# Another order of ScalarE's and VectorE's work in the filling of a five-convolution pipeline

**Trace summary.** How to read it: one execution, slowest core, us unless ns; L and a number is a source line. 1 busy time by engine, 2 the same in 40 slices (tenths; PEclk the granted TensorE clock), 3 DMA queues, 4 the chain that set the end, 5 groups by cost and what they waited for, 6 DMA issues and landing times.

```text
span 472.0 us, 16850 instructions; the slowest of 8 cores (469.6 to 472.0 us)
## 1 busy us (share of the span) xinstructions
PE 422.7 (90%) x7624; PEld 164.8 (35%) x7624; DVE 281.6 (60%) x514; ACT 306.6 (65%) x469; POOL 75.8 (16%) x154
## 2 busy tenths in 40 slices
PE   0037679799999999999999999999999999999995
PEld 0012223233343334333344333333433334343351
DVE  3996717695677493949485667749393614142524
ACT  6995697998295876768593949587666253334520
POOL 0001022212230004120401033000412040112010
PEclk9999599999999999999999999999999999999999
DMA  8741210000706052331506060605020110202104
GB/s 209 248 132 47 91 46 3 1 3 3 179 5 180 3 99 85 70 113 46 138 21 163 1 181 3 178 5 132 30 90 3 46 48 21 73 10 83 65 30 179
DMA packets 15623, 36.17 MB, mean 77 GB/s; under 512 B 2240, under 2 KB 3008, under 8 KB 15552
## 3 DMA queue, kind: packets, MB, share of 16 engines
q1 hardware_dynamic: 15552, 35.10, 25.6%
HBM read 18.31 MB, written 16.78 MB: 74 GB/s over the span
## 4 chain that ended last, share of the span: by engine, by line
PE 87%; ACT 6%; DVE 2%; issue 2%; DMA 1%; POOL 1%; SPq 0%; ACTq 0%; DVEq 0%; POOLq 0%
PE psum L330 51%; PE psum L348 32%; PE psum L311 4%; ACT sgn L435 1%; ACT low L439 1%; ACT t L472 1%; ACT dist L449 1%; DMA x_in<-in_x 1%; ACT mag L431 1%; DVE o L649 1%; ACT t L484 0%; POOL t L745 0%; DVE t L623 0%; DVE mag L584 0%; DVE big L581 0%
## 5 line engine op out<-in xcount | busy, mean ns | idle before, releaser
L330 PE MATMUL psum<-t,w 64*64 64x512 f32 (+1 forms) x2112 | 234.6, 588 | 1.0 <-POOL t L745 1.0
L348 PE MATMUL psum<-t,w 32*32 32x512 f32 (+2 forms) x4224 | 152.7, 598 | 15.6 <-ACT t L472 6.6
L484 ACT ACTIVATE t<-psum,b 128x2048 f32<-128x2048 f32 (+35 forms) x50 | 53.3, 1098 | 129.4 <-PE psum L330 70.2
L330 PEld LDWEIGHTS psum<-t,w 64*64 64x64 f32 x2112 | 77.6, 133 | 153.4 <-issue 148.9
L348 PEld LDWEIGHTS psum<-t,w 32*32 32x32 f32 x4224 | 68.0, 104 | 88.9 <-issue 63.1
L504 ACT ACTIVATE hid<-logs,ml,norm 128x64 f32<-128x64 f32 (+31 forms) x256 | 89.4, 446 | 5.7 <-PE psum L330 5.7
L719 POOL TENSOR_SCALAR t<-t,cst 128x4 f32<-128x4 f32 (+2 forms) x100 | 34.8, 372 | 291.2 <-ACT t L484 220.6
L649 DVE SCALAR_TENSOR_TENSOR o<-psum,b_out,t 128x256 f32<-128x256 f32 (+31 forms) x126 | 51.4, 480 | 34.1 <-PE psum L330 18.9
L633 DVE SCALAR_TENSOR_TENSOR t<-psum,b,t 128x512 f32<-128x512 f32 x64 | 43.6, 743 | 30.2 <-PE psum L330 15.6
L623 DVE TENSOR_SCALAR t<-psum,b 128x1024 f32<-128x1024 f32 (+17 forms) x25 | 22.2, 912 | 64.5 <-PE psum L330 36.8
L449 ACT ACTIVATE dist<-exps,middle 128x1032 uint16<-128x1032 uint16 (+2 forms) x35 | 38.2, 1092 | 3.0 <-DVE exps L569 3.0
(11 more groups left out here) (40 smaller groups left out, 142.1 us busy)
## 6 DMA issues: line engine op xcount, KB each, us to landing
out<-o SPq DMA_DIRECT2D x64, 256.0 KB, 4.3
x_in<-in_x SPq DMA_DIRECT2D x28, 516.0 KB, 6.6
x_in<-in_x SPq DMA_DIRECT2D x6, 387.0 KB, 6.3
w<-in_w SPq DMA_DIRECT2D x4, 192.0 KB, 7.5
raw<-in_w SPq DMA_DIRECT2D x1, 192.0 KB, 2.5
cst<-in_const SPq DMA_DIRECT2D x1, 130.5 KB, 5.2
scl<-in_scalars SPq DMA_DIRECT2D x1, 1.5 KB, 5.1
ml<-in_mlp SPq DMA_DIRECT2D x1, 1.5 KB, 5.0
```

The lines of the kernel that those rows point to most:

```text
L330: mm = pe.matmul(put[HALF * z:HALF * (z + 1), 2 * band + p, lo:lo + n], big_w[lanes, band, dx], cols(src, lanes, 2 * band + z), start=begi ...
L348: mm = pe.matmul(put[at:at + QUAD, 2 * band + p, lo:lo + n], small_w[lanes, band, dx], cols(src, lanes, 2 * band + z), start=begin and dx ...
L484: a = act.activation(t[l][:, slots, PITCH + at:PITCH + at + m], banks(l, i)[:, slots, off:off + m], ACT.Relu, bias=b[:, l:l + 1])
```

**Starting point.**

| | before |
|---|---|
| median time, us | 474.17 |
| profiled execution: time, us | 473.82 |
| span of its slowest core, us | 472.0 |
| busy TensorE / ScalarE / VectorE / GpSimd, us | 422.7 / 306.6 / 281.6 / 75.8 |
| TensorE busy in 0:20, 20:40, 40:60, 60:80, 80:100 us | 0.28, 8.60, 13.36, 17.48, 16.78 |
| TensorE busy in 100:440, 440:472 us | 340.0, 26.2 |
| granted TensorE clock in 30:40, 40:50, 50:60, 60:70 us | 1.00, 0.84, 0.65, 1.00 |
| ScalarE per half of 1032: mag, sgn, low, dist, mean us | 1.02, 1.01, 1.01, 1.09 |
| VectorE per half of 1032: front (0.50, 0.43, 0.67), back (0.42, then 4 of 0.66 to 0.70), us | 1.6, 3.3 |

**Computes.**

```python
# x: (32, 16, 256, 256) float32; all convolutions 3x3, 16 channels to 16, "same" padding
# layer 0: x and W are rounded to posit(8, 1) first
ax = jnp.clip(jnp.abs(x), minpos, maxpos)
e_tot = jnp.floor(jnp.log2(ax)); k = jnp.floor(e_tot / 2)
rlen = jnp.where(k >= 0, k + 2.0, -k + 1.0)
fbits = jnp.maximum(8 - 1.0 - rlen - 1, 0.0)
scale = jnp.exp2(e_tot); step = jnp.exp2(fbits)
q = sign(x) * clip((1.0 + jnp.round((ax / scale - 1.0) * step) / step) * scale, minpos, maxpos)
x = conv(q(x), q(W)) + b
# layers 1 and 2, each
x = conv(relu(conv(x, w1) + b1), w2) + b2 + x
# layer 3: a bias by row and column distance, through an MLP of 32 hidden units
nd = log(|c * rel| + 1) / (log(|c * pos| + 1) + EPS)        # rel = tril(i - j)
x = x + (relu(nd[..., None] * W1[0] + b1) @ W2 + b2)
```

**Patch.** It rewrites the order of calls in the filling on three engines; the regular loop for `s >= 4` stays. On ScalarE the first three operations of a unit (`take`) and its distance become separate items, and the distance is placed later or earlier by itself; `distance(0)` comes before the first half of x; read-outs of layer 0 (`evacuate_aligned`) stand directly behind the distance or read-out before them. On VectorE the weights are rounded (`back(0, ...)`) before `front(1)`; rounding (`round_half`) and fronts become separate items, with fronts before residuals. On the DMA queue `load` comes ahead of two of the stores of a stage.

```diff
@@ -268,12 +268,12 @@
 
             for s in range(LAST + 2):
 
+                load(2 * s + 8)
                 store(s - 4, 0)
                 store(s - 4, 1)
-                load(2 * s + 8)
+                load(2 * s + 9)
                 store(s - 4, 2)
                 store(s - 4, 3)
-                load(2 * s + 9)
             store(CHUNKS - 1, 0)
             store(CHUNKS - 1, 1)
             store(CHUNKS - 1, 2)
@@ -449,11 +449,15 @@
                 act.activation(dist[:, u % 2, 0:n], exps[:, u % 2, 0:n], ACT.Abs, scale=0.5, bias=middle[:]
                                ).then_inc(dist_ready, 1)
 
+            def take(u):
+
+                if u > len(PARTS):
+                    return
+                act.wait_ge(x_landed[(u - 1) % XBUFS], 16 * ((u - 1) // XBUFS + 1))
+                sign_and_magnitude(u)
+
             def take_half(k):
-
-                if k < len(PARTS):
-                    act.wait_ge(x_landed[k % XBUFS], 16 * (k // XBUFS + 1))
-                    sign_and_magnitude(k + 1)
+                take(k + 1)
                 if k <= len(PARTS):
                     distance(k)
 
@@ -508,44 +512,63 @@
             act.wait_ge(w0_landed, 16)
             sign_and_magnitude(0)
             act.wait_ge(middle_ready, 1)
-            take_x(0)
+            distance(0)
+            take(1)
+            distance(1)
+            take(2)
+            take(3)
+            distance(2)
+            take(4)
+            distance(3)
             act.wait_ge(consts_landed, 64)
             act.activation(flat[:], ml[:, 1:2], ACT.Relu).then_inc(flat_ready, 1)
-            take_x(1)
-            take_x(2)
-
-            take_half(6)
-            act.wait_ge(consts_landed, 64)
+            distance(4)
+
+
+            take(5)
+            take(6)
+            distance(5)
             evacuate_aligned(0)
-            take_half(7)
+            take(7)
+            distance(6)
+            distance(7)
+            take(8)
             evacuate_shifted(1, 0)
-            take_half(8)
             evacuate_aligned(1)
+            distance(8)
             act.activation(absc[:, 0:1], scl[:, 0:1], ACT.Abs).then_inc(ln_step, 1)
             act.activation(absc[:, 1:2], scl[:, 1:2], ACT.Abs, scale=scl[:, 2:3]).then_inc(ln_step, 1)
-            take_half(9)
+            take(9)
             evacuate_shifted(1, 1)
-            take_half(10)
+            distance(9)
             evacuate_aligned(2)
+            take(10)
+            distance(10)
+            take(11)
             act.wait_ge(ln_step, 1)
             act.wait_ge(rel_step, 3)
             act.activation(logs[:], logs[:], ACT.Ln, scale=absc[:, 0:1], bias=cst[:, C_ONE:C_ONE + 1]).then_inc(logs_ready, 1)
             act.wait_ge(norm_step, 1)
             act.activation(norm[:, 1, :], norm[:, 0, :], ACT.Ln, scale=absc[:, 0:1],
                            bias=cst[:, C_ONE:C_ONE + 1]).then_inc(ln_step, 1)
-            take_half(11)
             evacuate_shifted(1, 2)
-            take_half(12)
+            take(12)
             evacuate_shifted(3, 0)
+            distance(11)
             evacuate_aligned(3)
+            distance(12)
             hidden(0)
-            take_half(13)
+            take(13)
             evacuate_shifted(1, 3)
-            take_half(14)
+            distance(13)
             evacuate_shifted(3, 1)
+            take(14)
             evacuate_aligned(4)
-            take_half(15)
+            distance(14)
+            take(15)
             hidden(1)
+            take(16)
+            distance(15)
             for s in range(4, LAST):
                 evacuate_shifted(1, s)
                 evacuate_shifted(3, s - 2)
@@ -595,11 +618,7 @@
                     last = dve.tensor_tensor(twice, a[:, :, n // 2 - k:], c[:, :, n // 2 - k:], ALU.mult)
                 last.then_inc(q_ready, 1)
 
-            def posit_half(k):
-                if k >= len(PARTS):
-                    return
-
-                front(k + 2)
+            def round_half(k):
                 v, h = PARTS[k]
                 r0, r1 = JOBS[v]
                 at = 0 if v == 0 else r0 % RING_Q + 1
@@ -610,9 +629,11 @@
                 back(k + 1, q[:, slots, at * PITCH:(at + r1 - r0) * PITCH],
                      q[:, slots, 0:2 * PITCH] if r1 % RING_Q == 1 else None)
 
-            def posit_of(v):
-                posit_half(2 * v)
-                posit_half(2 * v + 1)
+            def posit_half(k):
+                if k >= len(PARTS):
+                    return
+                front(k + 2)
+                round_half(k)
 
             def evacuate_band1(i):
 
@@ -652,42 +673,65 @@
                     a.then_inc(read_out[4], 1)
 
             front(0)
+            back(0, wq[:], None)
             front(1)
-            back(0, wq[:], None)
-            posit_of(0)
-            posit_of(1)
-            dve.wait_ge(ramp_ready, 1)
+            round_half(0)
+            front(2)
+            front(3)
+            round_half(1)
+            front(4)
+            round_half(2)
+            round_half(3)
+            front(5)
+            front(6)
             dve.wait_ge(consts_landed, 64)
-            for band in range(BANDS):
-                dve.tensor_scalar(logs[:, band, :], ramp[:], 1.0 if band else -1.0, cst[:, C_REL + band:C_REL + band + 1],
-                                  ALU.mult, ALU.add).then_inc(rel_step, 1)
             dve.tensor_tensor(b_out[:, 0:1], b[:, 4:5], ml[:, 2:3], ALU.add).then_inc(b_out_step, 1)
             dve.wait_ge(b_out_step, 1)
             dve.wait_ge(flat_done, 1)
             dve.tensor_tensor(b_out[:, 1:2], b_out[:, 0:1], psum[:, 1, 0, 0:1], ALU.add).then_inc(b_out_step, 1)
+            round_half(4)
+            front(7)
+            round_half(5)
+            round_half(6)
+            front(8)
+            round_half(7)
+            front(9)
+            dve.wait_ge(ramp_ready, 1)
+            for band in range(BANDS):
+                dve.tensor_scalar(logs[:, band, :], ramp[:], 1.0 if band else -1.0, cst[:, C_REL + band:C_REL + band + 1],
+                                  ALU.mult, ALU.add).then_inc(rel_step, 1)
             dve.wait_ge(rel_step, 2)
             dve.tensor_scalar(logs[:], logs[:], 0.0, None, ALU.max).then_inc(rel_step, 1)
-            posit_of(2)
-            posit_of(3)
             dve.wait_ge(ln_step, 2)
             dve.tensor_scalar(norm[:, 0, :], cst[:, C_ROW:C_END], absc[:, 1:2], None, ALU.max
                               ).then_inc(norm_step, 1)
-            posit_half(8)
+            round_half(8)
+            front(10)
             residual(0)
-            posit_half(9)
+            round_half(9)
+            front(11)
+            evacuate_band1(0)
+            front(12)
             dve.wait_ge(ln_step, 3)
             dve.tensor_scalar(norm[:, 2, :], norm[:, 1, :], LN_EPS, None, ALU.add).then_inc(norm_step, 1)
             dve.wait_ge(norm_step, 2)
             dve.reciprocal(norm[:, 1, :], norm[:, 2, :]).then_inc(norm_step, 1)
             dve.wait_ge(norm_step, 3)
             dve.tensor_scalar(norm[:, 3, :], norm[:, 1, :], ml[:, 0:1], None, ALU.mult).then_inc(norm_step, 1)
-            evacuate_band1(0)
-            posit_half(10)
+            round_half(10)
+            round_half(11)
             residual(1)
-            posit_half(11)
+            front(13)
+            evacuate_band1(1)
+            round_half(12)
+            front(14)
+            residual(2)
+            round_half(13)
+            front(15)
             dve.wait_ge(b_out_step, 2)
-
-            for s in range(3, LAST):
+            result(0)
+
+            for s in range(4, LAST):
                 posit_half(2 * (s + 3))
                 evacuate_band1(s - 2)
                 posit_half(2 * (s + 3) + 1)
```

**Forecast.** TensorE hardly idles from about 86 us until the tail, so only filling it sooner helps. Gains of 10.8 us less 1.3 leave 9.5; half of 2.7 for the clock makes 10.9: 463.3 us, range 460 to 468.

**Outcome.** New time over old: 0.9755, so faster.

The changed kernel takes 462.22 us (median of 4 runs, 461.84 to 462.89) against 474.05 us of the kernel before in the same comparison (473.44 to 474.3): ratio 0.9755, 95% interval 0.974 to 0.9771, 11.8 us faster.

What follows compares the result with a forecast made beforehand.

Steps and rivals of the forecast that it cites:

- The start: First product of layer 0: starts near 25 us instead of 27.15, its ScalarE read-out at 28 instead of 31.02.
- The two read-outs: ScalarE's layer 0 read-outs: layer 1's first product starts near 31.4 instead of 34.34 us, its second near 44 instead of 50.87.
- Third and fourth chunks: TensorE's idles of 1.0 us before layer 1's third product and 3.2 us before 85.82 go; gain near 10.8 us.
- What it gives back: Residual 1 on VectorE, now behind two roundings and the norm chain: TensorE waits 1.3 us, once; 9.5 us left.
- The clock: Products at 50.87 and 85.82 us: gap ahead falls under 3 us; 2.7 us more if granted clock holds, half counted.
- The slower case: Roundings ahead of residuals hold TensorE's banks in several stages: some 12 us of new waits, near 476 us; chance 0.07.

**Why the prediction was right, and where it was not.**

**The main cause.** In the filling TensorE waited for read-outs of layer 0 that ScalarE held back behind conversions of later x. In the kernel before the second of them began at 48.77 us, 3.9 us after the read-out ahead of it; now it begins at 40.87, as the read-out ahead of it ends. Moving this one call in the old kernel alone gave 2.9 us (470.82 us). But the gain belongs to both engines' orders together: ScalarE's order alone took 474.52 us (nothing gained), VectorE's alone 484.67 (11 us lost), both 462.22. ScalarE's alone was 8 us ahead by the second product of layer 2 and lost 7.25 us at the third, where VectorE's read-out of layer 3 stood behind a front that waited for ScalarE; with that one VectorE call moved ahead of the front it took 467.98 us. The other 5.8 us came with the rest of VectorE's order: without it the first product started 2.3 us later, and TensorE waited 2.8 us for a late residual and ran the 3.83 us behind that wait at a lowered clock. (The DMA queue's new order came with it too. Its share was not measured; but in no trace, with the old or the new order, did ScalarE wait for x after 20 us.)

**The start: right.** The forecast was that rounding the weights before x lands and putting one front later starts the first product near 25 instead of 27.15 us. It started at 24.19 (median of eight cores 24.09, 2.3 us sooner). This too takes both engines: with ScalarE's order alone the median was 26.1 us, with VectorE's alone 26.3, before 26.35.

**The two read-outs: right.** Gains of 3 and near 7 us were forecast for the starts of layer 1's first and second product; the medians moved by 2.8 and 6.8.

**Third and fourth chunks: right in kind, 0.7 us small.** The waits of 1.0 and 3.2 us were to go, 10.8 us in all: they went (0.19 us is left), and the median moved by 11.5. Of the excess 0.4 us is a slip of addition (the 7 us so far and 1.0 and 3.2 make 11.2, not 10.8), and part is the clock's, below.

**What it gives back: right.** TensorE was to wait 1.3 us, once, for a residual behind two roundings; it waited 1.27 us, and with the residual put ahead of the second rounding the wait was gone and the kernel took 460.22 us.

**The clock: the step that missed on the core that counts.** The prediction took 2.7 us more if the granted clock holds, since the gap ahead of layer 1's second product falls below 3 us, and counted half. The gap did fall, from 6.64 to 2.74 us, yet in the profiled execution the granted clock dropped from 1.00 to 0.50 (2.4 to 1.2 GHz) in it on five of eight cores. On two of those it stayed down for most of the product (4.08 and 4.68 us for its parts, before 4.08 and 4.70), and one of them is the slowest core: there this term gave nothing. On the other three cores the product ran at the full rate, and their spans (457.6, 456.4, 456.7 us) are the shortest. From this product's start to the next one's takes 7.97 us before and 6.91 after as the mean of eight cores, 1.06 us less where 1.35 was counted. So the half was near as a mean, from the wrong picture: the time is that of the slowest core, and in this execution the term came up on other cores only. The reasoning behind it, that a product after 3.2 us of idling had run fast, leaned on one core: on cores 0, 2, 3 and 4 of the kernel before the small part of the same product took 3.1 to 3.8 us instead of 2.35. With the gap filled by 20 matmuls that nothing reads, the clock stayed at 1.00 on all eight cores and the product took 5.8 us, where it had taken 8.5 on the slowest core, so the gap is what costs the clock; the filler made the product start 1.4 us later behind the one before it and took the gain away (462.27 us).

**Why the total came out near (463.3 forecast, 462.22 measured).** On the slowest cores 9.5 us were forecast without the clock and 11.4 measured. The missing 1.9 us are covered by two things that the sum did not have, 0.5 us in layer 1's first product and 0.9 us inside the small part of layer 2's third, and by a start 0.8 us sooner than reckoned (2.96 us on these two cores, of which 0.6 is x landing sooner, 6.08 instead of 6.68 us); that is 2.2, and the other terms came out 0.3 us lower between them. So the forecast was right by its terms up to 9.5. That it came within 1.1 us of the time is in part luck: 1.35 us counted for the clock stood where small terms were missing.

**The slower case** (roundings ahead of residuals hold the banks, 12 us) did not come with both orders together. Waits for banks of a related kind did come with one engine's order alone: 7.25 us for VectorE's read-out behind a front and a rounding, 6.5 us for ScalarE's behind a distance, and, with the first of these mended, 2.8 us for a residual behind two roundings.

**What to carry to other kernels.**

Where two in-order engines feed each other and a third, the order of calls on both is one thing to be changed together: one engine's better order can cross with the other's old one and lose at one place (here at 94 us) all that it won before it. When a reorder shows nothing, look in the trace for a lead that was won and then lost before giving it up. Put a read-out on which the busiest engine waits directly where its input ends, and count a clock gain only if it comes on every core, the slowest above all.

**What the runs showed of the hardware.**

- One kernel's eight cores, with the same program, differ in when the granted clock falls. In the changed kernel it fell to 0.50 near 42 us on cores 0, 1, 4, 5 and 6, near 30 us on cores 3 and 7, and in neither place on core 2. The Trainium skill's "TensorE: Matmul & The Clock Gate" (The HAM clock gate, What's actually happening) says that the gate goes by how busy the array has been recently. By that, the trace agrees: the filled gap kept 1.00 on eight of eight.
- The clock row is not the whole truth. Layer 1's first small part took 4.06 us on five of eight cores while the row said 1.00, as long as the 4.08 us at a recorded 0.50, where the full rate gives 2.34 us. The Trainium skill's "TensorE: Matmul & The Clock Gate" warns (Seeing it yourself) that the clock's trace events have been observed to be unreliable; here a duration of a known shape tells the level better than the row.
- A VectorE operation with two inputs took 2.35 instead of 0.69 us while GpSimd copied a ring's end. Timelines of VectorE and of GpSimd after:

```profile
56.78 2.35 DVE L609 TENSOR_TENSOR mag<-mag,big 128x1032 bf16<-128x1032 bf16 x1
```

```profile
56.68 1.90 POOL L789 COPY t<-t 128x2064 f32<-128x2064 f32 x1 [2.21 <-ACT t L476]
```

It happened again at 102.88 us (2.28 us, the copy at 102.58, 2.03 us long), and both times on all eight cores. Each time the operation ended 0.55 us after the copy did, as if it had stood still for nearly all of it. The Trainium skill's "GPSIMD Engine Reference" (Specifications) names an SBUF interface shared with VectorE, with contention for instructions of two SBUF inputs; the trace agrees. It cost TensorE nothing here, and no run took the copy away.
